# The second feed-forward's bias product and addition moved ahead of the last expert's fold, and the close's centring and row maximum put beside GpSimd's power

**Profiler page.** How to read it: one execution, slowest core, us unless ns; L and a number is a source line. 1 busy time by engine, 2 the same in 40 slices (tenths; PEclk the granted TensorE clock), 3 DMA queues, 4 the chain that set the end, 5 groups by cost and what they waited for, 6 DMA issues and landing times.

```text
span 325.7 us, 5292 instructions; the slowest of 8 cores (321.7 to 325.7 us)
## 1 busy us (share of the span) xinstructions
PE 222.8 (68%) x1689; PEld 179.7 (55%) x1689; DVE 195.7 (60%) x1087; ACT 95.7 (29%) x291; POOL 22.0 (7%) x55
## 2 busy tenths in 40 slices
PE   4999999999999999888986000000021347999971
PEld 4865658899999977667585000000011126998850
DVE  0367673556344367547435899999999635544744
ACT  0448770422211288833232020000000000231750
POOL 1000000100000541010103000000000000000000
PEclk9999999999999999999999555555555555899996
DMA  7998999810000970000000100010010000000000
GB/s 162 259 340 257 260 309 331 267 53 2 0 0 2 270 247 2 2 0 3 0 2 6 26 2 1 9 18 3 4 19 8 0 0 2 1 0 2 2 0 8
DMA packets 14973, 23.43 MB, mean 72 GB/s; under 512 B 5849, under 2 KB 8417, under 8 KB 14562
## 3 DMA queue, kind: packets, MB, share of 16 engines
q1 hardware_dynamic: 12898, 22.76, 23.4%
q10 hardware_dynamic: 2048, 0.34, 0.7%
HBM read 22.35 MB, written 0.07 MB: 69 GB/s over the span
## 4 chain that ended last, share of the span: by engine, by line
PE 52%; DVE 30%; issue 10%; ACT 4%; DMA 2%; POOLq 0%; POOL 0%; SPq 0%; DVEq 0%; ACTq 0%
DVE arena L1185 8%; PE bank L700 8%; DVE best L1181 7%; PE bank L365 6%; PE bank L300 6%; DVE best L1175 5%; PE bank L686 4%; PE bank L384 4%; PE bank L577 3%; PE bank L1458 2%; PE bank L406 2%; PE bank L1359 2%; ACT probs L461 2%; PE bank L1469 2%; DMA arena<-w_wk 2%
## 5 line engine op out<-in xcount | busy, mean ns | idle before, releaser
L1290 PE MATMUL bank<-arena,pack 32*16 32x17 f32 x64 | 3.9, 195 | 65.7 <-DVE arena L1185 65.7
L1290 PEld LDWEIGHTS bank<-arena,pack 32*16 32x16 f32 x64 | 2.1, 102 | 67.5 <-issue 56.9
L300 PE MATMUL bank<-ident 128*128 128x128 f32 x268 | 37.5, 295 | 1.7 <-POOL tiny L1697 1.7
L300 PEld LDWEIGHTS bank<-ident 128*128 128x128 f32 x268 | 34.9, 208 | 3.3 <-POOL tiny L1697 1.7
L1175 DVE TENSOR_TENSOR best<-arena 64x16 f32<-64x16 f32 x158 | 26.8, 170 | 7.0 <-DMA arena<-dnat 1.2
L1185 DVE TENSOR_TENSOR_SCAN arena<-best,arena 64x17 f32<-64x17 f32 x158 | 29.6, 187 | 0.1
L700 PE MATMUL bank<-xnT,arena 128*128 128x256 f32 x128 | 29.1, 381 | 0.6 <-DVE work L765 0.6
L461 ACT ACTIVATE probs<-logit,nmx 128x256 f32<-128x256 f32 x48 | 24.0, 500 | 15.3 <-DVE nmx L502 13.4
L365 PE MATMUL bank<-work 64*128 64x256 f32 (+2 forms) x160 | 27.7, 394 | 0.3 <-DVE work L1592 0.2
L700 PEld LDWEIGHTS bank<-xnT,arena 128*128 128x128 f32 x128 | 23.7, 190 | 3.9 <-DVE work L765 1.0
L1394 ACT COPY arena<-arena 64x256 f32<-64x256 f32 x2 | 0.8, 402 | 84.5 <-DVE arena L1383 84.5
(11 more groups left out here) (298 smaller groups left out, 380.1 us busy)
## 6 DMA issues: line engine op xcount, KB each, us to landing
arena<-w_g SPq DMA_DIRECT2D x1, 2176.0 KB, 13.1
arena<-w_u SPq DMA_DIRECT2D x1, 2176.0 KB, 18.6
arena<-w_d SPq DMA_DIRECT2D x1, 2176.0 KB, 23.3
arena<-w_w SPq DMA_DIRECT2D x1, 2048.0 KB, 16.4
arena<-w_gate SPq DMA_DIRECT2D x1, 1792.0 KB, 14.6
arena<-w_up SPq DMA_DIRECT2D x1, 1792.0 KB, 20.5
arena<-w_wk SPq DMA_DIRECT2D x1, 512.0 KB, 5.9
arena<-w_wq SPq DMA_DIRECT2D x1, 512.0 KB, 8.3
```

The lines of the kernel that those rows point to most:

```text
L300: pe.matmul(bk[:, 0:P], ident[:, :], ident[:, :], start=True, stop=True)
```

**Starting point.**

- time, median of 3 runs: 328.31 us (326.91 to 328.5)
- profiled execution, its own time: 327.87 us
- profiled execution, span of the slowest core (core 5): 325.7 us
- spans of the 8 cores: 321.7 to 325.7 us
- granted TensorE clock, die 0 and die 1: 0.837 and 0.837
- PE, DVE, ACT, POOL busy: 222.8, 195.7, 95.7, 22.0 us
- f2's last `down` to the end: from 294.29 us on
- the close, first operation after the last attention's addition: from 318.73 us on

**Task.**

```python
def _L2_ffn_ref(x, Wg, W1, b1, W2, b2):          # 8 experts, top 2, D = 128, F = 512
    ...
    h = relu(einsum('td,edf->etf', xs, W1) + b1[:, None, :])
    out_e = einsum('etf,efd->etd', h, W2) + b2[:, None, :]
    picked = out_e[sel, tok[:, None]]
    out = einsum('tk,tkd->td', weights, picked)

def _L3_ffn_ref(x, packed_weight, weight_scale, bias):
    ...                                           # w: ternary weights times weight_scale
    act_scale = 127.0 / maximum(max(abs(x), axis=-1, keepdims=True), 1e-05)
    x_dq = clip(round(x * act_scale), -128.0, 127.0) / act_scale
    return einsum('bsi,oi->bso', x_dq, w) + bias

x = x + _L2_ffn_ref(_layernorm(x), ...)
x = x + _L3_xattn_ref(_layernorm(x), ...)
x = x + _L3_ffn_ref(_layernorm(x), ...)
```

**Modification.** In f2, TensorE makes the bias product between the last two `down` calls, and VectorE adds it to `xb` before the last expert's fold, which then signals that `xb` is complete. In the close, VectorE centres the row and takes its largest absolute value without waiting for GpSimd's power; the maximum is multiplied by it afterwards, and the power and the quantisation factor go into one operation on the centred row. The rounding constant is added and taken off around the two limits in another order.

```diff
+        def ln_var(dve, link, n):
...
             link(last)
             dve.tensor_scalar(ve[:, 0:nt], mv[:, 1:2 * nt:2], EPS, None, ALU.add).then_inc(sm_["var_ready"], 1)
+
+        def ln_dve(dve, link, n):
+            nt = LN_TILES[n]
+            ln_var(dve, link, n)
             dve.wait_ge(sm_["rstd_ready"], n + 1)
...
             down(E2 - 2)
-            down(E2 - 1)
             pe.wait_ge(sm_["f2_cTc"], 1)
             pe.matmul(bY[:, 0:D], coefT[:, :], b2t[:, :], start=True, stop=True).then_inc(sm_["f2_y"], 1)
+            down(E2 - 1)
...
                     p = e - 2
+                    if p == E2 - 1:
+                        dve.wait_ge(sm_["f2_acc"], p)
+                        dve.wait_ge(sm_["f2_y"], 1)
+                        link(dve.tensor_tensor(xb[:, 0:D], xb[:, 0:D], bY[:, 0:D], ALU.add))
+                    elif p:
+                        dve.wait_ge(sm_["f2_acc"], p)
                     dve.wait_ge(sm_["f2_down"], p + 1)
-                    if p:
-                        dve.wait_ge(sm_["f2_acc"], p)
                     dve.scalar_tensor_tensor(out=xb[:, 0:D], in0=bO[p % 2][:, 0:D], scalar=coef[:, p:p + 1],
-                                             in1=xb[:, 0:D], op0=ALU.mult, op1=ALU.add).then_inc(sm_["f2_acc"], 1)
-            dve.wait_ge(sm_["f2_acc"], E2)
-            dve.wait_ge(sm_["f2_y"], 1)
-            dve.tensor_tensor(xb[:, 0:D], xb[:, 0:D], bY[:, 0:D], ALU.add).then_inc(sm_["x_done"], 1)
+                                             in1=xb[:, 0:D], op0=ALU.mult, op1=ALU.add) \
+                        .then_inc(sm_["x_done" if p == E2 - 1 else "f2_acc"], 1)
...
         def f3_dve(dve, link):
-            ln_dve(dve, link, 7)
-            dve.wait_ge(sm_["xn_ready"], sum(LN_TILES))
-
-            link(dve.tensor_reduce(sm[:, 0:1], xn[:, 0:D], AX.X, ALU.max, apply_absolute_value=True))
-            link(dve.tensor_scalar(sm[:, 2:3], sm[:, 0:1], 1e-5, None, ALU.max))
+            centred, scaled, near = (cx[:, o:o + D] for o in (0, 512, 768))
+            ln_var(dve, link, 7)
+            at = link.mark(dve.tensor_scalar(centred, xb[:, 0:D], mv[:, 0:1], None, ALU.subtract))
+            link.after(at)
+            link(dve.tensor_reduce(sm[:, 0:1], centred, AX.X, ALU.max, apply_absolute_value=True))
+            dve.wait_ge(sm_["rstd_ready"], 8)
+            link(dve.tensor_scalar(sm[:, 2:3], sm[:, 0:1], rstd[:, 0:1], 1e-5, ALU.mult, ALU.max))
             link(dve.reciprocal(sm[:, 4:5], sm[:, 2:3]))
             link(dve.tensor_scalar(sm[:, 0:1], sm[:, 4:5], 127.0, None, ALU.mult))
-            link(dve.tensor_scalar(cx[:, 0:D], xn[:, 0:D], sm[:, 0:1], ROUND, ALU.mult, ALU.add))
-            link(dve.tensor_scalar(cx[:, 512:512 + D], cx[:, 0:D], ROUND, 127.0, ALU.subtract, ALU.min))
-            dve.tensor_scalar(qi[:, :], cx[:, 512:512 + D], -128.0, None, ALU.max).then_inc(sm_["f3_q"], 1)
+            link(dve.tensor_scalar(scaled, centred, rstd[:, 0:1], sm[:, 0:1], ALU.mult, ALU.mult))
+            link(dve.tensor_scalar(near, scaled, 127.0, ROUND, ALU.min, ALU.add))
+            dve.tensor_scalar(qi[:, :], near, ROUND, -128.0, ALU.subtract, ALU.max).then_inc(sm_["f3_q"], 1)
```

More of the change, by code:

```diff
@@ L268, in build @@
         XNT4 = 5
-        def ln_dve(dve, link, n):
+        def ln_var(dve, link, n):
             nt = LN_TILES[n]
```

**Forecast.** Both edits were taken to lie on chains that set the end: f2's last fold after `down`, and VectorE's close after GpSimd's power. Gains of 0.25 + 0.56 = 0.8 us off 328.31 gave 327.5 us, between 326.2 and 328.7.

**Effect.** New time over old: 0.9967, so close to no change.

| | before | after |
|---|---|---|
| time, median of 10 runs each | 327.69 us | 326.85 us |
| ratio to before, 95% interval | | 0.9967 [0.9952, 0.9982] |
| profiled execution, its own time | 327.87 us | 326.64 us |
| its span, slowest core | 325.7 us (core 5) | 324.8 us (core 7) |
| time less the slowest core's span | 2.17 us (that execution) | 1.78 to 1.84 us (10 runs) |

The account below looks back on a forecast made before the run.

Parts of the forecast that it names:

- The addition leaves f2's path: End of f2: 0.29 us for the addition and 0.14 us between fold and addition leave the path, about 0.43 us.
- The bias product pushes the last `down`: TensorE, f2: the 0.48 us product fills a 0.23 us wait, delaying `down` 0.15 to 0.25 us; f2's net gain about 0.25 us.
- The maximum ends just as the power is there: Close: centring and maximum end near 320.08, power at 320.10; the operation on the maximum starts at 320.12, not 320.80, gaining 0.68 us.
- 0.06 us each for the operations that read one column more: Close: the operation on the maximum and the scaling read an extra column, each costing 0.06 us.
- the close's gain: Close: net gain about 0.56 us, from the 0.68 us earlier start less the extra column reads; the rest keeps its length.
- The slower way: Close gains nothing, `down` delayed 0.48 us against 0.43 saved: about 328.4 us; chance of over 0.5% slower 0.07.

**Why the prediction came out right, and where its terms were off.**

The main cause of the faster time is the close. Its centring and its row maximum used to come after GpSimd's power and now run beside it: from the close's first operation to the kernel's last VectorE operation it took 4.61 us before and 4.10 us after. With that edit alone the kernel took 0.9972 [0.9953, 0.999] of the time before. A further 0.36 us, which lie outside the spans and are told below, went with this edit too. The f2 edit adds 0.21 us; alone it gave 1.0001 [0.9988, 1.0015], which the timing cannot tell from nothing. Together they take 0.73 us off the stretch that both edits lie in, which runs on each core from VectorE's hidden values of the last expert in f2 to the kernel's last VectorE operation: 30.08 us before, 29.35 us after. The prediction had 0.8 us for this. Its 327.5 us was reckoned from 328.31 us, the median of three runs; ten runs gave 327.69 us before and 326.85 us after.

- **The addition leaves f2's path (forecast 0.43 us).** From the start of the last fold to the next normalisation, 0.81 us became 0.38 to 0.39 us. The size is right. The 0.14 us that the prediction saw between fold and addition were a wait for the bias product, which ended 0.05 us after the fold and released the addition 0.09 us later. With only the product moved, the addition followed the fold after 0.04 us.
- **The bias product pushes the last `down` by 0.15 to 0.25 us.** The fold did come 0.21 us later, but only part of it is this. The product occupied TensorE for 0.41 us, not for the 0.48 us of its record, and TensorE had waited 0.23 us at this point: the last `down` started 0.11 us later and took 1.16 instead of 1.13 us. With the product moved and everything else as before, the fold came 0.14 us later. The other 0.07 us is a term that the prediction did not have: the fold waits for two semaphores, and the change wrote the one released last (TensorE's) second. Then it is a queue step of its own. The size was met by luck, by two errors that cancel.
- **The maximum ends just as the power is there, and the next operation starts 0.68 us earlier.** The pairing was wrong and its size nearly right. The maximum was done 0.11 us before the power, since centring started 0.07 us after the start of the operation in front of it, whose record is 0.15 us long, and not after its end. The prediction chained the records end to end. The power remained the last to come, and the operation started 0.10 us after it, not 0.02 us; it was the same kind of queue step. The start moved by 0.64 us, from 2.07 to 1.43 us after the close's first operation. With the power left out of the chain, the operation started 0.03 us after the maximum and the stretch fell from 29.35 to 29.16 us, so the power and the wait for it set this point.
- **0.06 us each for the operations that read one column more.** Met exactly: 0.15 to 0.21 us, and 0.29 to 0.35 us. 0.64 less 0.12 is 0.52 us, the close's gain within 0.01 us; 0.56 was forecast.
- **The slower way, in which power and full-width operations hold each other up and the product delays `down` by its whole length, did not occur.** The power took 0.55 us before and after, the centring 0.28 us and the maximum 0.29 us beside it, against 0.28 us for the maximum with GpSimd idle. The Trainium skill, GPSIMD Engine Reference, section 8 (Key points), tells of contention with VectorE operations in a 2-port mode or with two SBUF inputs; for a power of one column per row, no lengthening shows in this case.

Writing the wait that is released last as the first of the two, in both places, took the stretch from 29.35 to 29.21 us, all of the 0.14 us that the two queue steps cost. That settles the missing term.

The ratio's centre is 1.1 us, more than the 0.73 us, and the rest need not be chance. The device time is longer than the slowest core's span, and this difference moved too:

| kernel | time against before, means | slowest span against before, means | the stretch against before | time less slowest span, all runs |
|---|---|---|---|---|
| kernel before | | | | 2.10 to 2.23 us |
| f2 edit alone | -0.07 us | -0.07 us | -0.21 us | 2.11 to 2.20 us |
| close's edit alone | -0.89 us | -0.54 us | -0.51 us | 1.76 to 1.85 us |
| both, waits in the other order | -1.27 us | -0.91 us | -0.87 us | 1.75 to 1.87 us |
| both, as in the change | -1.1 us (own session, by the ratio) | | -0.73 us | 1.78 to 1.84 us |

The first two columns are uncertain by about 0.2 us (standard error). Within that, the spans shrank by what the stretch shows, and with the close's edit another 0.36 us left the time outside the spans: 0.73 + 0.36 = 1.09 us for the whole change. The prediction had no term for it. Its cause stays open. The traces do not reach outside the span, and the store at the end is issued 0.38 us after the start of the last VectorE operation before and after. It goes with one thing on the pages: the three kernels with about 1.8 us count 5293 instructions, and the four with 2.10 us or more count 5292, among them the one that has the close's edit without its wait for the power (2.12 us, one run). That is a relation, not a cause.

Nothing shows a gain ahead of the stretch. Its start lay on average over the 8 cores at 291.10 us before and 291.22 us after, in one execution each. It differs between the cores of one execution by 4 us, and that is the noise from which the slowest core is drawn.

**What to carry to other kernels.**

Where the change is far smaller than the run-to-run spread, fix two events that the change does not touch, one ahead and one behind, and compare the stretch between them on every core: here it repeated within 0.04 us while the spans differed by 4 us. An operation that can go into an idle wait is free there, but look at what it costs the engine that feeds it: moving only the product gave nothing, and moving the addition with it gave the gain. Look also at the time less the slowest span, which held a third of this gain. And when an operation waits for two semaphores, write the one that is released last first in this style of kernel; the chain of waits shows the wrong order as a queue step in front of the operation.

**What the runs showed of the hardware.**

- An operation that waited for two semaphores had one wait on itself and the other as a step of VectorE's queue. A late wait that became such a step (0.02 us, between gaps of 0.03 and 0.04 to 0.05 us) started the operation 0.10 us after its release; a late wait on the operation itself started it after 0.02 to 0.03 us. The difference, 0.07 us, was the same for a release by TensorE and by GpSimd. The two folds before the last one show it too: the pair took 0.80 us with the late wait second and 0.73 us after the change, which wrote it first. The Trainium skill, Perfetto Trace Analysis, section "DVE / Act Engine Instruction (TENSOR_ADD, Activation, etc)", draws a wait queue from which an operation moves on as soon as its semaphores are satisfied; the trace agrees for the wait on the operation itself, at 0.02 to 0.03 us.
- Two VectorE operations with no wait between them overlapped in their records: the centring started at 318.95, 0.08 us before the record of the operation in front of it ended at 319.03. The Trainium skill, VectorE: DVE Perf Modes, section "The DRAIN you can't avoid", says that a next operation that is not held starts earlier; the trace agrees by these 0.08 us.
- Two products of 8 rows occupied TensorE for 0.41 us in the chain after the change, where eight of 128 rows (`down` or `up` of an earlier expert) occupied it for 0.89 us; each of the two costs nearly twice one of the eight.
- Device time less the slowest core's span took one of two values, 1.75 to 1.87 us in 34 runs of three kernels and 2.10 to 2.23 us in 45 runs of four, in every session. Which of the two goes with the kernel and not with the execution; why, no run here shows.
